# Small sums of the attention weights on TensorE: in slices of eight matmuls behind the tiles of the pair stage, with three score banks there

## What was changed

`weight_columns` is cut into eight steps of eight matmuls, one behind each of eight tiles of the pair stage; `other_sums` into 16 steps of eight matmuls, one behind each of 16 tiles, of which the last seven are own tiles; its eight matmuls on `x_row` stay together behind the last step. The casts of the weights move from the tiles 16 to 9 ahead of the own stage to the eight tiles that follow the last weight sums of the pair stage. The reads of the results move with the steps: the last one from behind the own stage's sixth tile to behind its ninth. The fourth score bank is given up from the first tile of the pair stage on and not only from the own stage on.

```diff
--- before.py
+++ after.py
@@ -61,13 +61,13 @@
     unit = {}
 
     holds = {}
-    own0 = None
+    pair0 = None
 
     def add(kind, row, blk, t, pv=False, first=False, last=False, kept=(), taken=(), pair=None):
         nonlocal v, o
         other = kind == "other"
         k = len(tiles)
-        bank = k % RING if own0 is None else (k - own0) % (RING - 1)
+        bank = k % RING if pair0 is None else (k - pair0) % (RING - 1)
         tiles.append(Tile(k, kind, row, blk, t, v if pv else None, len(accs) if pv else None, first, last,
                           o if other else None, kept, taken, pair, bank, holds.get(bank)))
         holds[bank] = tiles[-1]
@@ -99,6 +99,7 @@
                 if c < g * GROUP:
                     free.append(unit.pop((c, g)))
                     free.sort()
+    pair0 = len(tiles)
     pairs, w = [], QB // 2
     while w:
         pairs += [(a + i, a + w + j) for a in range(0, QB, 2 * w) for i in range(w) for j in range(w)]
@@ -115,7 +116,6 @@
             for t in range(TPB):
                 add("flip", j * TPB + t, i, t, True, t == 0, t == TPB - 1, pair=p - 1)
             accs.append(i)
-    own0 = len(tiles)
     for i in range(QB):
         for t in range(TPB):
             add("direct", i * TPB + t, i, t, True, t == 0, t == TPB - 1)
@@ -154,6 +154,9 @@
     TURNED = 2 * CH
     EXP_SLOTS = PER_GROUP + 2
     W_LAG = PER_GROUP + 1
+    CAST0 = PAIR0 + W_LAG + 1
+    W_AT, W_STEPS = CAST0 + NB + 2, 8
+    O_AT, O_STEPS = W_AT + W_STEPS + 3, 16
 
 
     z_copy, z_prior, newest = {}, {}, {}
@@ -556,9 +559,9 @@
                 if tile.kind == "other":
                     row_exps(tile)
                     keep_rows(tile)
-                if 0 <= tile.k - (OWN0 - 2 * NB) < NB:
-                    high_weight(tile.k - (OWN0 - 2 * NB))
-                if tile.k == OWN0 + 2:
+                if 0 <= tile.k - CAST0 < NB:
+                    high_weight(tile.k - CAST0)
+                if tile.k == W_AT + W_STEPS:
                     act.wait_ge(wcol_ps, 1)
                     nc.scalar.copy(w_pair[:, :, 0], ps[:, SIDE, W_COL:W_COL + NT]).then_inc(wh_done, 1)
             act.wait_ge(h_ps, 1)
@@ -802,13 +805,13 @@
                     add_weight(others[w - W_LAG])
                 if w % PER_GROUP == 0 and 1 <= w // PER_GROUP <= GROUPS:
                     row_sums(w // PER_GROUP - 1)
-                if 0 <= k - 1 - (OWN0 - 2 * NB) < NB:
-                    low_weight(k - 1 - (OWN0 - 2 * NB))
-                if k == OWN0 + 3:
+                if 0 <= k - 1 - CAST0 < NB:
+                    low_weight(k - 1 - CAST0)
+                if k == W_AT + W_STEPS + 1:
                     dve.wait_ge(wh_done, 1)
                     nc.vector.tensor_tensor(w_pair[:, :, 1], ps[:, SIDE, W_COL:W_COL + NT], w_pair[:, :, 0], ALU.subtract
                                             ).then_inc(wp_done, 1)
-                if k == OWN0 + TPB + 1:
+                if k == O_AT + O_STEPS + 1:
 
                     dve.wait_ge(o_ps, 1)
                     nc.vector.tensor_reduce(osum[:], ps[:, SIDE, 0:2 * CH].rearrange("p (k a) -> p k a", k=CH),
@@ -971,27 +974,32 @@
                                                 start=(a == 0), stop=(a == 1))
                 last.then_inc(zb_done, 1)
 
-            def weight_columns():
-
-
-                pe.wait_ge(wl_cast, NB)
-                pe.wait_ge(sub_done, tiles[OWN0 - 1].v + 1)
-                for t in range(NT):
+            def weight_columns(step):
+
+                if step == 0:
+                    pe.wait_ge(wl_cast, NB)
+                    pe.wait_ge(row_exp, OTHERS)
+                    pe.wait_ge(sub_done, others[-1 - GROUP].v + 1)
+                for t in range(step * NT // W_STEPS, (step + 1) * NT // W_STEPS):
                     for w in (wh, wl):
                         last = nc.tensor.matmul(ps[:, SIDE, W_COL + t:W_COL + t + 1], w[:, t * P:(t + 1) * P], ones16[:],
                                                 start=(w is wh), stop=(w is wl))
-                last.then_inc(wcol_ps, 1)
-
-            def other_sums():
-
-                pe.wait_ge(wp_done, 1)
-                for k in range(CH):
-                    o = 2 * k
-                    for t in range(NT):
-                        nc.tensor.matmul(ps[:, SIDE, o:o + 2], xTh[:, t, k * P:(k + 1) * P], w_pair[:, t, :],
-                                         start=(t == 0), stop=False)
-                        last = nc.tensor.matmul(ps[:, SIDE, o:o + 1], xTl[:, t, k * P:(k + 1) * P], w_pair[:, t, 0:1],
-                                                start=False, stop=(t == NT - 1))
+                if step == W_STEPS - 1:
+                    last.then_inc(wcol_ps, 1)
+
+            def other_sums(step):
+
+                if step == 0:
+                    pe.wait_ge(wp_done, 1)
+                k, part = step * CH // O_STEPS, step % (O_STEPS // CH)
+                o = 2 * k
+                for t in range(part * NT * CH // O_STEPS, (part + 1) * NT * CH // O_STEPS):
+                    nc.tensor.matmul(ps[:, SIDE, o:o + 2], xTh[:, t, k * P:(k + 1) * P], w_pair[:, t, :],
+                                     start=(t == 0), stop=False)
+                    nc.tensor.matmul(ps[:, SIDE, o:o + 1], xTl[:, t, k * P:(k + 1) * P], w_pair[:, t, 0:1],
+                                     start=False, stop=(t == NT - 1))
+                if step < O_STEPS - 1:
+                    return
                 for k in range(CH):
                     for t in range(CH):
                         last = nc.tensor.matmul(ps[:, SIDE, 2 * CH + k:2 * CH + k + 1], x_row[0:1, t, k * P:(k + 1) * P],
@@ -1055,10 +1063,10 @@
                 done = tiles[k - LAG]
                 if done.v is not None:
                     context(done)
-                if k == OWN0 + 1:
-                    weight_columns()
-                if k == OWN0 + TPB:
-                    other_sums()
+                if 0 <= k - W_AT < W_STEPS:
+                    weight_columns(k - W_AT)
+                if 0 <= k - O_AT < O_STEPS:
+                    other_sums(k - O_AT)
                 if after >= TPB and after % TPB == 0:
                     gather_sums(after // TPB - 1)
                 if after >= TPB and after % TPB == 2:
```

## What the kernel has to compute

```python
def _L0_conv_ref(x, gamma, w1, b1, w2, b2):          # x: (4, 256, 64, 64) float32
    mu = jnp.mean(x, axis=1, keepdims=True)
    var = jnp.var(x, axis=1, keepdims=True)
    x_norm = (x - mu) * jax.lax.rsqrt(var + EPS)
    x_flat = x_norm.reshape(B, C, H * W)
    correlation = jnp.einsum('bcn,bcm->bnm', x_flat, x_flat)
    attn = jax.nn.softmax(correlation, axis=-1)
    context = jnp.einsum('bcm,bnm->bcn', x_flat, attn).reshape(B, C, H, W)
    s = jnp.mean(context + x, axis=(2, 3))
    h = jax.nn.relu(s @ w1.T + b1)
    cw = jax.nn.sigmoid(h @ w2.T + b2)
    return x + gamma * (context * cw[:, :, None, None])
```

## Where the time went without the edit

| what | value |
|---|---|
| time, median of 3 runs | 452.79 us (452.68 to 453.0) |
| the profiled execution, its own time | 452.11 us |
| its span (slowest core) | 450.3 us |
| PE busy | 413.3 us (92%) |
| DVE busy | 368.7 us (82%) |
| ACT busy | 294.6 us (65%) |
| POOL busy | 141.8 us (31%) |
| granted TensorE clock, by core | 0.966 to 0.970 |

### One profiled run, no edit

One profiled execution on the slowest core, in us unless ns is written; L12 is line 12 of the kernel. 1 busy time (PEld: TensorE's weight loads), 2 busy tenths in 40 slices (PEclk: granted clock), 3 DMA queues, 4 the chain that ended last, 5 costly groups with the idle time before them and its releaser, 6 DMA issues.

```text
span 450.3 us, 7140 instructions; the slowest of 8 cores (448.9 to 450.3 us)
## 1 busy us (share of the span) xinstructions
PE 413.3 (92%) x2282; PEld 213.7 (47%) x2282; DVE 368.7 (82%) x630; ACT 294.6 (65%) x634; POOL 141.8 (31%) x153
## 2 busy tenths in 40 slices
PE   5747789999999999999999999999999999999960
PEld 0214345544444545445454545455455456756640
DVE  3974996787988989999999999999787996357755
ACT  1617778877786886878768777756767875355301
POOL 4533445222222313223122122433344454223302
PEclk9979899999999999999999999999999999889995
DMA  8502113452534344354453453776997878435504
GB/s 225 160 4 47 32 29 59 76 89 51 91 68 75 65 77 74 68 95 70 70 95 67 75 93 57 131 128 115 257 159 130 143 126 153 84 61 95 95 9 186
DMA packets 22055, 42.57 MB, mean 95 GB/s; under 512 B 3136, under 2 KB 3200, under 8 KB 22016
## 3 DMA queue, kind: packets, MB, share of 16 engines
q0 software_dynamic: 18432, 33.56, 43.5%
q1 hardware_dynamic: 3584, 8.52, 5.8%
HBM read 6.42 MB, written 2.10 MB: 19 GB/s over the span
## 4 chain that ended last, share of the span: by engine, by line
PE 68%; DVE 17%; issue 7%; ACT 5%; DMA 2%; POOL 0%; DVEq 0%; ACTq 0%; SPq 0%
PE ps L911 30%; PE ps L942 30%; DVE cacc L731 3%; PE ps L924 2%; DVE weight L751 2%; ACT e_ring L540 2%; DVE keep L619 2%; DVE t_ring L711 2%; DVE stats L591 2%; PE ps L916 2%; PE ps L962 2%; DMA store<-xt 2%; DVE xl L633 1%; ACT store L516 1%; DVE store L847 1%
## 5 line engine op out<-in xcount | busy, mean ns | idle before, releaser
L421 POOL DMA_DIRECT2D zsum<-e_ring x128 | 110.7, 883 | 276.7 <-ACT e_ring L540 248.0
L711 DVE SCALAR_TENSOR_TENSOR t_ring<-ps,shift 128x512 f32<-128x512 f32 x128 | 87.4, 685 | 46.9 <-PE ps L911 22.1
L911 PE MATMUL ps<-xh 128*128 128x512 f16 (+3 forms) x288 | 106.5, 370 | 13.3 <-ACT store L516 7.2
L536 ACT ACTIVATE eh_ring<-t_ring 128x512 f16<-128x512 f32 x128 | 80.5, 629 | 41.3 <-DVE t_ring L711 29.0
L516 ACT ACTIVATE store<-ps,nbias 128x512 f32<-128x512 f32 x128 | 86.8, 680 | 30.8 <-DVE weight L751 28.9
L911 PE MATMUL ps<-xl,xh 128*128 128x512 f16 (+3 forms) x288 | 106.5, 370 | 0.0
L911 PE MATMUL ps<-xh,xl 128*128 128x512 f16 (+3 forms) x288 | 106.3, 370 | 0.0
L942 PE MATMUL ps<-eh_ring,xTh 128*128 128x512 f16 x256 | 97.7, 382 | 0.0
L942 PE MATMUL ps<-eh_ring,xTl 128*128 128x512 f16 x256 | 97.5, 381 | 0.0
L942 PE MATMUL ps<-el_ring,xTh 128*128 128x512 f16 x256 | 97.5, 381 | 0.0
L719 DVE TENSOR_TENSOR el_ring<-e_ring,eh_ring 128x512 f16<-128x512 f32 x128 | 87.7, 686 | 11.5 <-ACT e_ring L540 10.6
(11 more groups left out here) (95 smaller groups left out, 308.2 us busy)
## 6 DMA issues: line engine op xcount, KB each, us to landing
zsum<-e_ring POOLq DMA_DIRECT2D x128, 256.0 KB, 3.3
store<-xt SPq DMA_DIRECT2D x8, 512.0 KB, 9.7
store<-xq SPq DMA_DIRECT2D x4, 512.0 KB, 8.5
out<-store SPq DMA_DIRECT2D x6, 256.0 KB, 2.3
out<-store SPq DMA_DIRECT2D x1, 512.0 KB, 3.4
w1T<-w1t SPq DMA_DIRECT2D x1, 64.0 KB, 11.7
w2T<-w2t SPq DMA_DIRECT2D x1, 64.0 KB, 11.3
b1c<-b SPq DMA_DIRECT2D x1, 0.2 KB, 10.6
```

The costliest lines, as they stand in the source:

```text
L421: nc.gpsimd.dma_start(zsum[:, z_copy[v], cols(tile.blk)], e_ring[:, v % E_SLOTS, :], accum_op=ALU.add).then_inc(z_added[v % E_SLOTS], 16)
L536: nc.scalar.activation(eh_ring[:, v % RING, :], t_ring[:, v % EXPONENTS, :], ACT.Exp).then_inc(eh_done, 1)
L711: nc.vector.scalar_tensor_tensor(t_ring[:, tile.v % EXPONENTS, :], ps[:, tile.bank, :], float(2.0 ** (-2 * XS)), shift[:, cols(tile.blk)], ...
L911: last = nc.tensor.matmul(ps[:, slot, new:], a[:, k, m:m + P], c[:, k, n:n + BLK - new], start=(k == 0 and a is xh and c is xh), stop=(k = ...
```

## Measured

About level: a run takes 0.35% more time than it did.

The changed kernel takes 454.36 us (median of six runs, 453.92 to 454.78) against 452.62 us for the kernel before, timed beside it: a ratio of 1.0035 (95% interval 1.0024 to 1.0046), 1.7 us slower. The forecast was 450.7 us, and the measured time lies outside its range. In a few executions further down the cores of one die or of both ran at a lower clock and took several per cent longer; the ratios leave these out. The profiled execution took 454.05 us with a span of 452.2 us on its slowest core.

What follows compares the result with a forecast made beforehand. The prediction took TensorE's back-to-back matmuls to bound the kernel where the change acts. A clock gain of 3.4 us less a new wait of 1.3 us gave -2.1 us: 450.7 us, between 449.0 and 453.8.

Steps and rivals of the forecast that it cites:

- TensorE sets the end where the change acts: From the pair stage to the last block the chain of waits is TensorE's matmuls back to back; no matmul is removed.
- Three score banks and the moved casts cost nothing: From the pair stage on, VectorE has 1.4 us in hand before the bank is needed; moved casts follow running weight sums.
- Slicing keeps the clock at 2.4 GHz where it fell before, worth 3.4 us: Granted clock averaged 0.72 from 388 to 400 us; full clock with sliced bursts returns 0.28 x 12 = 3.4 us.
- All 192 small matmuls cost 4.8 us, sliced or not: Sliced in eights behind tiles, the small matmuls still cost 4.8 us, 0.2 us a slice; x_row's eight stay in one piece.
- One new wait of 1.3 us at the first gather: VectorE reads the sums in the tile after which TensorE's gather needs them, behind other work; TensorE waits about 1.3 us.
- The sum, -3.4 + 1.3 = -2.1 us: Clock gain of 3.4 us less the new wait of 1.3 us makes the kernel 2.1 us faster: 450.7 us.
- its strongest way to the other side: x_row matmuls, wait and gather lie so close that the clock falls again; 3.4 us not won, wait remains: 454.1 us.

## Afterwards

### Why the prediction was wrong

The main cause: the last read of the sums by VectorE moved to the very tile after which TensorE's first gather needs the bank, so TensorE stood still for 1.5 us there, and behind this wait and the gather's sixteen one-column matmuls its clock fell to the lower level (0.50, 1.2 GHz), which cost another 1.7 us on seven of eight cores and 3.4 on the eighth in the profiled execution. With the read put one tile earlier, and nothing else changed, the wait and the fall were both gone and the kernel took 449.96 us against 451.94 for the kernel before it on the same chip (ratio 0.9954, where the changed kernel had 1.0035).

- *TensorE sets the end where the change acts.* Right in the pair stage, where the chain of waits is TensorE back to back before and after. At the first gather it no longer held: there the changed kernel's chain runs through VectorE.
- *Three score banks and the moved casts cost nothing.* Right: the kernel before with these two parts alone took 452.29 us against 451.94, a ratio of 1.0004 (0.9994 to 1.0014), and TensorE waited for VectorE nowhere in the pair stage.
- *Slicing keeps the clock at 2.4 GHz where it fell before, worth 3.4 us.* Right in the pair stage and at the x_row matmuls (0.98 us instead of 1.79). The 3.4 us were read from one core. This fall cost 3.4 us on six cores before and 1.7 on two, 3.0 on average, and no core shows it after.
- *All 192 small matmuls cost 4.8 us, sliced or not.* A smaller miss, short by some 0.6 us. A slice of eight takes 0.18 us and lengthens what follows it by 0.03 to 0.06 us. With the read one tile earlier, so without the wait and the fall, the stretch from the first flip tile to the first of the matmuls that spread the gather's result took 116.4 us; before it took 118.8 on average, or 115.8 without its 3.0 of clock loss.
- *One new wait of 1.3 us at the first gather.* Right in its place and its cause: VectorE's low part, accumulation and reads came first, and TensorE waited 1.5 us on every core. The forecast set 0.60, 0.60 and 1.13 us for VectorE's three instructions and 0.3 for the reads against one context of 1.29. In the trace of the kernel before the 1.13 is the step from 293.80 to 294.93 and one 0.60 that from 295.59 to 296.19 (start us, us, instruction):

```profile
294.93 0.74 DVE L751 SCALAR_TENSOR_TENSOR weight<-store,rz_row,weight 128x512 f32<-128x512 f32 x1
...
296.19 0.68 DVE L719 TENSOR_TENSOR el_ring<-e_ring,eh_ring 128x512 f16<-128x512 f32 x1
```

- *The sum, -3.4 + 1.3 = -2.1 us.* This is the step that failed. It took the clock gain as won once the old fall was gone, and put the new wait's own effect on the clock at nothing; that the x_row matmuls, the wait and the gather bring a fall of their own was only its strongest way to the other side (454.1 us). The fall came, and it does not come without the wait: with the read one tile earlier the x_row matmuls and the gather stood as close as ever, and the clock stayed at 1.00. Nor does it need the slices: in the kernel before, with its bursts whole, moving VectorE's read as late as in the changed kernel, and nothing else, brought the same wait, a second fall and 456.19 us against 451.94 (ratio 1.0091). The clock gain shrank from 3.0 to 1.1 us on the average of the cores (a loss of 1.9 after), and -1.1 + 1.5 + 0.6 is +1.0, near the 1.2 us by which the eight cores' stretch grew. That the 454.1 us came so near the measured 454.36 is partly luck: it gave up the whole 3.4 us and had no cost for the slices, where 1.9 us were lost to the new fall and 0.6 to the slices.
- *What stays open.* The stretch explains 1.2 us of the timed 1.7, whose interval (1.1 to 2.1) doesn't tell the two apart. In the profiled executions the slowest core's span grew by 1.9 us, 1.3 of them because its stretch began later, ahead of all slices; that start differs between cores by 2.6 us before and 2.1 after, and it wasn't followed through more executions. Whether the wait would bring the fall without the gather's small matmuls behind it wasn't tried.

With the fall behind the wait added, the sum is -3.4 + 1.3 + 1.7 = -0.4 us, near no gain even without the cost of the slices: the place of one read gave most of the gain back.

### What to carry to other kernels

When a burst of small matmuls is spread out, look at where its consumer ends up: a result that is read in the tile in which its bank is needed again made TensorE wait here for all that VectorE had queued ahead of it in that tile (1.5 us), not for the read alone. Price a wait of TensorE together with the small matmuls that follow it, by the granted clock of the windows behind it. With the read one tile earlier, slices of eight left the clock at 2.4 GHz on every core. With the column sums in one piece of 64 and the weighted sums in two pieces of 64 one tile apart, the kernel took 450.86 us, against 449.96 for slices of eight with the early read: the clock stayed up behind the single piece, and fell behind the two on four of eight cores. On the other four cores the slices cost about 0.4 us more than these pieces.

### What the runs showed of the hardware

A wait of 1.5 us followed by sixteen one-column matmuls (1.9 us) was followed by half clock on every core of the changed kernel, while with the read one tile earlier the same sixteen matmuls without the wait left the granted clock at 1.00 on all cores.

The old fall came with no idle time at all: TensorE had been busy without a gap, 3.2 us of it with 128 matmuls of one and two columns, 25 ns apart, then with the eight on x_row. On six cores the clock fell late in that run or within the first of the x_row matmuls (on the slowest core the granted clock is 1.00 from 389 to 390 us and 0.62 from 390 to 391, and the run ends at 390.3); on the two that lost only 1.7 us it fell about when the x_row matmuls ended. On this the Trainium skill says something else: "TensorE: Matmul & The Clock Gate", in the section "Loop structure matters more than you think", counts matmuls that stay back to back as what keeps the clock up. These did stay back to back, and the granted clock from 388 to 400 us was 0.72 on the slowest core; here the measurement decides.

The same code met the fall on some cores and not on others: with two pieces of 64 matmuls one tile apart, and the x_row matmuls behind them, on four of eight in one execution. What decides it was not tried. A single piece of 64 (1.58 us) between full tiles was followed by a granted clock of 1.00 on all eight cores.
